# Query and key parts stacked straight from their tiles, the trip through memory left out

### What does this kernel compute?

```python
att = jnp.einsum('bhqd,bkd->bhqk', q, k) * scale            # self-attention, one k and v for all heads
att = jax.nn.softmax(jnp.where(causal[None, None, :, :], att, -jnp.inf), axis=-1)
x = _layernorm(x + merge(jnp.einsum('bhqk,bkd->bhqd', att, v)) @ w_proj)

q = _rmsnorm((x @ Wq).reshape(B, L, H, hd).transpose(0, 2, 1, 3), q_gamma)
k = _rmsnorm(k_of(ctx @ Wkv), k_gamma)
attn = jax.nn.softmax(jnp.einsum('bhld,bhmd->bhlm', q, k) * scale, axis=-1)
x = _layernorm(x + merge(jnp.einsum('bhlm,bhmd->bhld', attn, v)) @ Wproj)

w = (weights >= 0.0) * 2.0 - 1.0
x = _layernorm(x + jnp.clip(jnp.einsum('bsi,oi->bso', x, w) * scale + bias, -MAX_VAL, MAX_VAL))
```

### What does the change do?

The spill buffers and their transfers go. Each part is copied from its tile to its slots as soon as that part is written: two transfers (one a chunk of 128 partitions) for each of six slots, twelve transfers of 64 KB for each of the three sets of parts. The part tiles are doubled. The weights are queued in two later groups with semaphores of their own. All lists of ORDER are written anew.

```diff
-Q_RUNS = ((0, 0, 3), (3, 0, 2), (5, 0, 1))
-K_RUNS = ((0, 0, 1), (1, 0, 1), (2, 0, 2), (4, 1, 2))
+Q_SLOTS = ((0, 3, 5), (1, 4), (2,))
+K_SLOTS = ((0, 1, 2), (3, 4), (5,))
...
     "SP": """
-qXspill@5 kXstack@5 qXstack@5 mS@3 qSstack@2 mX@5 kXspill@4 store@8 qSspill@1 loadX loadR@3 loadC@3
+loadR@4 kXstack:0@5 kXstack:1@5 qXstack:0@5 kXstack:2@5 qXstack:1@5 qXstack:2@5 mS@3 store@8 weights:1@3 loadC@3
+qSstack:0@2 qSstack:1@2 qSstack:2@2 weights:0@2 mX@5 loadX
...
     "PE": """
-kv:1@4 maxX:0@5 maxX:1@5 qkS:0@3 qkS:1@3 maxX:2@5 t2X@6 maxX:3@5 maxX:4@5 maxX:5@5 t3X@6 qkS:2@3 maxX:6@5 qkS:3@3
-maxX:7@5 qkS:4@3 maxX:8@5 qkS:5@3 qkS:6@3 qkS:7@3 x1T@4 maxX:9@5 maxX:10@5 qkS:8@3 maxX:11@5 qkS:9@3 qkS:10@3
-maxX:12@5 maxX:13@5 qkS:11@3 q@4 maxX:14@5 maxX:15@5 kvS@1 kX@4 vT@2 mX@5 pvS:0@3 pvS:1@3 maxS:0@2 qkX:0@5 qkX:1@5
-t1S:0@3 qkX:2@5 maxS:1@2 qkX:3@5 maxS:2@2 qkX:4@5 qkX:5@5 maxS:3@2 t1S:1@3 qkX:6@5 maxS:4@2 qkX:7@5 qkX:8@5 qX@4
-qkX:9@5 maxS:5@2 qkX:10@5 pvX:0@5 qkX:11@5 x2T@6 qkX:12@5 t2S@3 qkX:13@5 maxS:6@2 maxS:7@2 qkX:14@5 maxS:8@2 qkX:15@5
-ffn@6 maxS:9@2 maxS:10@2 t3S@3 maxS:11@2 pvX:1@5 qS mS@2 kv:0@3 t1X:0@5 t1X:1@5
+qkX:11@5 qkX:12@5 maxS:8@2 x2T@6 qkX:13@5 maxS:9@2 qkX:14@5 qkX:15@5 pvX:0@5 qX@4 maxS:10@2 ffn@6 maxS:11@2 t3S@3 mS@2
+pvX:1@5 kv:0@3 qS t1X:0@5 kv:1@3 maxX:0@4 maxX:1@4 qkS:0@2 qkS:1@2 t1X:1@5 maxX:2@4 qkS:2@2 qkS:3@2 maxX:3@4 qkS:4@2
+t2X@5 maxX:4@4 maxX:5@4 qkS:5@2 qkS:6@2 maxX:6@4 t3X@5 qkS:7@2 qkS:8@2 maxX:7@4 qkS:9@2 maxX:8@4 maxX:9@4 maxX:10@4
+qkS:10@2 qkS:11@2 maxX:11@4 pvS:0@2 maxX:12@4 x1T@3 maxX:13@4 maxX:14@4 maxX:15@4 q@3 mX@4 kvS vT@1 kX@3 pvS:1@2
+maxS:0@1 maxS:1@1 qkX:0@4 qkX:1@4 qkX:2@4 maxS:2@1 t1S:0@2 maxS:3@1 qkX:3@4 qkX:4@4 qkX:5@4 maxS:4@1 t1S:1@2 qkX:6@4
+maxS:5@1 qkX:7@4 maxS:6@1 qkX:8@4 qkX:9@4 maxS:7@1 qkX:10@4 t2S@2
...
     "DVE": """
...
+maxS:2@1 t1S:0@2 ln2@5 maxS:3@1 maxS:4@1 t1S:1@2 maxS:5@1 maxS:6@1 maxS:7@1 qN@3 maxS:8@1 maxS:9@1 kXLow@3 ln3@6
+qXRest@3 fBias@5 maxS:10@1 maxS:11@1 qLow sum1@2 qXLow@3
...
-        partS = sb("partS", [P, PARTS, DC, T], BF16)
+        partS = [sb(f"partS{j}", [P, PARTS, DC, T], BF16) for j in range(2)]
...
-        partX = {n: sb(n + "_parts", [P, PARTS, DC, T], BF16) for n in "kq"}
+        partX = {n: [sb(f"{n}_parts{j}", [P, PARTS, DC, T], BF16) for j in range(2)] for n in "kq"}
...
-            def spilling(tag, parts):
-                def emit(b, k):
-                    sp.wait_ge(signal[tag + "_low"], done(b, tag + "_low"))
-                    if b >= 1:
-                        sp.wait_ge(signal[tag + "_stacked"], done(b - 1, tag + "_stacked"))
-                    sp.dma_start(spill[tag].rearrange("a c p t -> p (a c) t"),
-                                 parts[:, :, :, :].rearrange("p a c t -> p (a c) t"))\
-                        .then_inc(signal[tag + "_spilled"], 16)
-                return emit
-
-            def stacking(tag, runs, dst, scores):
-                def emit(b, k):
+            def stacking(tag, parts, slots, dst, scores):
+
+                def emit(b, part):
                     if b >= 1:
                         sp.wait_ge(signal[scores], done(b - 1, scores))
-                    sp.wait_ge(signal[tag + "_spilled"], done(b, tag + "_spilled"))
-                    src = spill[tag].rearrange("a c (e h) t -> (a c e) h t", h=H)
-                    for slot, part, n in runs:
-                        sp.dma_start(dst[slot * HD:(slot + n) * HD, :, :], src[part * HD:(part + n) * HD, :, :])\
-                            .then_inc(signal[tag + "_stacked"], 16)
+                    ready = tag + ("_high", "_mid", "_low")[part]
+                    sp.wait_ge(signal[ready], done(b, ready))
+                    for slot in slots[part]:
+                        for c in range(DC):
+                            row = slot * HD + c * HC
+                            sp.dma_start(dst[row:row + HC, :, :], parts[b % 2][:, part, c, :])\
+                                .then_inc(signal[tag + "_stacked"], 16)
                 return emit
...
+            sp.dma_start(wkvx[:, :, :], wkv.rearrange("(c p) n -> p c n", p=P)).then_inc(wkv_in, 16)
+
+            def load_weights(b, k):
+
+                if b:
+                    return
+                if k == 0:
+                    for dst, src in ((qg, q_gamma), (kg, k_gamma)):
...
+                    for dst, src in ((wp, w_proj), (wqx, wq)):
+                        sp.dma_start(dst[:, :, :], src.rearrange("(c p) n -> p c n", p=P)).then_inc(proj_in, 16)
+                else:
+                    for dst, src in ((wpx, wproj), (wf, ffn_wT)):
+                        sp.dma_start(dst[:, :, :], src.rearrange("(c p) n -> p c n", p=P)).then_inc(late_in, 16)
```

More of the change, by code:

```diff
@@ L34 @@
 MAX_S, MAX_X = 12, 16
-SET_UP_AT = 8
 ORDER = {
     "SP": """
-qXspill@5 kXstack@5 qXstack@5 mS@3 qSstack@2 mX@5 kXspill@4 store@8 qSspill@1 loadX loadR@3 loadC@3
+loadR@4 kXstack:0@5 kXstack:1@5 qXstack:0@5 kXstack:2@5 qXstack:1@5 qXstack:2@5 mS@3 store@8 weights:1@3 loadC@3
+qSstack:0@2 qSstack:1@2 qSstack:2@2 weights:0@2 mX@5 loadX
 """,
     "PE": """
-kv:1@4 maxX:0@5 maxX:1@5 qkS:0@3 qkS:1@3 maxX:2@5 t2X@6 maxX:3@5 maxX:4@5 maxX:5@5 t3X@6 qkS:2@3 maxX:6@5 qkS:3@3
-maxX:7@5 qkS:4@3 maxX:8@5 qkS:5@3 qkS:6@3 qkS:7@3 x1T@4 maxX:9@5 maxX:10@5 qkS:8@3 maxX:11@5 qkS:9@3 qkS:10@3
@@ L51 @@
 """,
     "ACT": """
[L53 to L56, removed]
+expX:5@5 expX:6@5 expX:7@5 expX:8@5 expX:9@5 expX:10@5 expX:11@5 expX:12@5 expX:13@5 kXMid@4 x2T@6 t2S@3 expX:14@5
@@ L57 @@
+kHigh@1 expX:15@5 qX@4 qXMid@4 otX:0@5 mS@2 otX:1@5 kv:0@3 qS kv:1@3 expS:0@2 expS:1@2 expS:2@2 expS:3@2 t2X@5
+expS:4@2 expS:5@2 kSq@3 expS:6@2 expS:7@2 expS:8@2 expS:9@2 x1T@3 expS:10@2 expS:11@2 kMid@1 qMid mX@4 q@3 otS:0@2
+qSq@3 kX@3 kvT vS@1 otS:1@2 expX:0@4 expX:1@4 expX:2@4 expX:3@4 expX:4@4
 """,
     "DVE": """
-maxX:4@5 maxX:5@5 sum2@6 maxX:6@5 ln1@4 maxX:7@5 maxX:8@5 maxX:9@5 maxX:10@5 maxX:11@5 maxX:12@5 maxX:13@5 kN@4
-maxX:14@5 maxX:15@5 qSum@4 mX@5 stats2@6 kXRest@4 kLow@2 qLow@1 kXLow@4 maxS:0@2 t1S:0@3 maxS:1@2 maxS:2@2 qN@4
@@ L61 @@
-aggr2@6 maxS:3@2 t1S:1@3 ln3@7 qXRest@4 ln2@6 maxS:4@2 qXLow@4 maxS:5@2 maxS:6@2 maxS:7@2 maxS:8@2 fBias@6 maxS:9@2
-fClip@6 fSum@6 sum1@3 maxS:10@2 kRest@1 maxS:11@2 stats3@6 stats1@3 mS@2 qRest t1X:0@5 t1X:1@5 aggr3@6 aggr1@3
-maxX:0@4 maxX:1@4 maxX:2@4 maxX:3@4 kSum@3
+fClip@6 stats1@3 mS@2 setFfn@4 aggr1@3 fSum@6 stats3@6 kRest@1 qRest t1X:0@5 maxX:0@4 maxX:1@4 t1X:1@5 maxX:2@4
+maxX:3@4 maxX:4@4 maxX:5@4 maxX:6@4 kSum@3 setGamma@2 sum2@5 maxX:7@4 ln1@3 maxX:8@4 maxX:9@4 maxX:10@4 maxX:11@4
@@ L64 @@
+maxX:12@4 maxX:13@4 maxX:14@4 maxX:15@4 kN@3 mX@4 kLow@1 stats2@5 aggr2@5 qSum@3 kXRest@3 aggr3@6 maxS:0@1 maxS:1@1
+maxS:2@1 t1S:0@2 ln2@5 maxS:3@1 maxS:4@1 t1S:1@2 maxS:5@1 maxS:6@1 maxS:7@1 qN@3 maxS:8@1 maxS:9@1 kXLow@3 ln3@6
+qXRest@3 fBias@5 maxS:10@1 maxS:11@1 qLow sum1@2 qXLow@3
 """,
     "POOL": """
-mask:5@1 rsQ@2 rstd2@4 vX:0@2 vX:1@2 rstd1@1 rstd3@4 mask:0 rsK@1 mask:1 mask:2 mask:3 mask:4
+vX:0@2 vX:1@2 rstd1@1 mask:0 mask:1 mask:2 rsK@1 mask:3 mask:4 mask:5 rstd2@3 rstd3@4 rsQ@1
@@ L106 @@
     "qS_high": 1, "qS_mid": 1, "qS_low": 1, "kS_high": 1, "kS_mid": 1, "kS_rest": 1, "kS_low": 1,
-    "qS_spilled": 16, "kX_spilled": 16, "qX_spilled": 16,
-    "qS_stacked": 16 * len(Q_RUNS), "qX_stacked": 16 * len(Q_RUNS), "kX_stacked": 16 * len(K_RUNS),
+    "qS_stacked": 16 * SLOTS * DC, "qX_stacked": 16 * SLOTS * DC, "kX_stacked": 16 * SLOTS * DC,
     "maxS_high": 1, "maxX_high": 1, "maxS_stacked": 32, "maxX_stacked": 32,
@@ L125, in decoder_program @@
 def decoder_program(nc, xT_d, x_d, ctxT_d, w_q, w_kv, w_proj, wq, wkv, wproj, q_gamma, k_gamma, ffn_wT, ffn_scale,
-                    ffn_bias, out, spill):
+                    ffn_bias, out):
     es = ExitStack()
@@ L218, in decoder_program @@
         wa_in = sem("wa_in")
-        weights_in = sem("weights_in")
+        wkv_in = sem("wkv_in")
+        gammas_in = sem("gammas_in")
+        proj_in = sem("proj_in")
+        late_in = sem("late_in")
         ones_set = sem("ones_set")
@@ L248, in __getitem__, with run @@
                 return self.bank[at]
[L250 to L253, removed]
+        def run(engine, steps):
+            for step, k, b in program_of(engine):
                 steps[step](b, k)
-        n_weights = 16 * (5 + 2 * DC + 2)
         block = es.enter_context(nc.Block())
@@ L266, in _ @@
                 .then_inc(signal["cT_in"], 16)
[L267 to L274, removed]
+            sp.dma_start(wkvx[:, :, :], wkv.rearrange("(c p) n -> p c n", p=P)).then_inc(wkv_in, 16)
[5 more added lines that the diff above has]
+                        for c in range(DC):
+                            sp.dma_start(dst[:, c:c + 1],
+                                         src[c * HC:(c + 1) * HC].unsqueeze(1).to_broadcast([HC, H]))\
+                                .then_inc(gammas_in, 16)
+                    for dst, src in ((wp, w_proj), (wqx, wq)):
[3 more added lines that the diff above has]
```

(68 more changed lines are left out.)

### What does the profiler show before the change?

One profiled execution on the slowest core, in us unless ns is written; L12 is line 12 of the kernel. 1 busy time (PEld: TensorE's weight loads), 2 busy tenths in 40 slices (PEclk: granted clock), 3 DMA queues, 4 the chain that ended last, 5 costly groups with the idle time before them and its releaser, 6 DMA issues. The chain is left out here.

```text
span 767.6 us, 15792 instructions
## 1 busy us (share of the span) xinstructions
PE 679.6 (89%) x5488; PEld 467.1 (61%) x5504; DVE 578.3 (75%) x1193; ACT 426.4 (56%) x865; POOL 324.8 (42%) x301
## 2 busy tenths in 40 slices
PE   3788789999999999999999999999999998966683
PEld 2454557676767666676767676766666675543342
DVE  3543687888979797989888888979797988584623
ACT  1246267674838474756667584838475756634040
POOL 1025453544527180908263544627181808251001
PEclk9889799999999999999999999999999999987675
DMA  6232545353545446372726263545536360605000
GB/s 194 60 90 44 140 79 147 74 145 62 146 84 138 105 99 146 65 179 43 188 55 163 56 161 68 150 94 138 106 94 136 75 134 18 150 18 121 29 1 27
DMA packets 68094, 77.18 MB, mean 101 GB/s; under 512 B 8112, under 2 KB 63152, under 8 KB 63408
## 3 DMA queue, kind: packets, MB, share of 16 engines
q1 hardware_dynamic: 68016, 76.18, 42.2%
HBM read 52.56 MB, written 23.07 MB: 99 GB/s over the span
## 5 line engine op out<-in xcount | busy, mean ns | idle before, releaser
L831 DVE TENSOR_REDUCE peakX<-work 128x2 f32<-128x512 f32 x256 | 159.4, 680 | 21.4 <-PE work L434 21.4
L702 ACT ACTIVATE ptX<-score 128x512 f32<-128x512 f32 x256 | 140.2, 602 | 13.7 <-PE score L471 12.1
L694 ACT ACTIVATE ptS<-score 128x512 f32<-128x512 f32 x192 | 103.4, 625 | 28.2 <-PE score L457 27.5
L1041 POOL TENSOR_SCALAR_AFFINE_SELECT ptS<-ptS 128x512 f32<-128x512 f32 (+1 forms) x96 | 83.2, 894 | 59.5 <-ACT ptS L694 59.5
L471 PE MATMUL score<-qaX,kaX 98*128 98x256 bf16 x512 | 92.3, 283 | 9.0 <-DMA qaX<-negX 6.4
L434 PE MATMUL work<-kaX,qaX 96*128 96x256 bf16 x512 | 87.4, 278 | 12.0 <-DMA qaX<-spill_qX 6.9
L817 DVE TENSOR_REDUCE peakS<-work 128x2 f32<-128x512 f32 x128 | 83.7, 680 | 18.7 <-PE work L415 18.7
L1054 POOL TENSOR_TENSOR q_rsq<-q_msq,halfpow 128x32 f32<-128x32 f32 x16 | 86.9, 5432 | 2.3
L1054 POOL TENSOR_TENSOR k_rsq<-k_msq,halfpow 128x32 f32<-128x32 f32 x16 | 86.9, 5432 | 2.3
L1064 POOL COPY vaX<-kvraw 128x256 f32<-128x256 f32 x32 | 12.5, 419 | 178.2 <-PE out_bank L510 178.2
L1072 POOL TENSOR_SCALAR ve<-mv 128x2 f32<-128x2 f32 x48 | 10.8, 225 | 177.4 <-DVE mv L927 177.4
(11 more groups left out here) (117 smaller groups left out, 1346.5 us busy)
## 6 DMA issues: line engine op xcount, KB each, us to landing
kaX<-spill_kX SPq DMA_DIRECT2D x32, 256.0 KB, 4.8
spill_qS<-partS SPq DMA_DIRECT2D x16, 384.0 KB, 4.0
qaS<-spill_qS SPq DMA_DIRECT2D x16, 384.0 KB, 4.6
spill_kX<-k_parts SPq DMA_DIRECT2D x16, 384.0 KB, 2.8
spill_qX<-q_parts SPq DMA_DIRECT2D x16, 384.0 KB, 2.7
qaX<-spill_qX SPq DMA_DIRECT2D x16, 384.0 KB, 7.0
xT<-in_xT SPq DMA_DIRECT2D x16, 256.0 KB, 4.0
ctxT<-in_ctxT SPq DMA_DIRECT2D x16, 256.0 KB, 4.0
```

Of the source, the lines that this page charges most:

```text
L694: act.activation(dst.rearrange("p h q -> p (h q)"), score_of(b, "S", c)[:, :], ACT.Exp, scale=SCALE)\
L702: act.activation(ptX[:, kt, h:h + 2, :].rearrange("p h q -> p (h q)"), score_of(b, "X", c)[:, :], ACT.Exp, scale=SCALE).then_inc(signal["e ...
L831: dve.tensor_reduce(top[:, t, h:h + 2], w[:, :].rearrange("p (h k) -> p h k", h=2), AX.X, ALU.max).then_inc(w.drained, 1)
L1041: pool.affine_select(out=pt, in_=pt, compare_op=ALU.is_ge, fill=0.0, base=0, pattern=[[0, heads], [1, P]], channel_multiplier=-1).then_inc ...
```

### How long did it take before?

| | before |
|---|---|
| median time (lowest to highest) | 769.77 us (769.62 to 769.86) |
| the profiled execution's own time | 769.42 us |
| its span in the trace | 767.6 us |
| PE (TensorE) busy | 679.6 us, 89% |
| DVE (VectorE) / ACT (ScalarE) / POOL (GpSimd) busy | 75% / 56% / 42% |
| PE busy in each 40 us from 180 to 580 us | 38.64 to 38.70 us |
| PE busy, 0 to 100 us / 660 to 768 us | 71.17 us / 71.32 us |
| DMA moved | 77.18 MB, 68,094 packets |
| spill_qS, spill_kX, spill_qX: issue to landing | 4.0, 2.8, 2.7 us (384 KB each) |
| qaX read back, three transfers: issue to landing | 7.0, 7.9, 8.2 us |

### What happened to the run time?

The kernel now needs 42.6% more time.

The changed kernel took 1100.63 us (median of four runs, 1090.71 to 1114.49) against 769.69 us. The longest of the four, which is also the profiled one (1114.49 us, a span of 1112.6 us), ran at a lower mean granted clock than the others (0.804 against 0.813 to 0.817) and is left out of the ratio: 1.426 times as long (95% interval 1.422 to 1.430).

A forecast was written before the change was run, and what follows sets the result against it. TensorE was taken to bound the steady part, so only its idle time and fill and drain latency could be won: 769.8 - 12 - 5 - 2 = 750.8 us, predicted as 751 us, 8 chances in 10 between 738 and 768.

The forecast's parts named there:

- the new lists and the shorter way: Forecast gains: about 12 us less TensorE idle in the middle, 5 us in the fill and 2 us in the drain.
- the sum that let the cross stacks come in time: Between one set's last cross scores and the next's first maximum: 24 issues plus landing, 13 us, fit TensorE's about 16 us.
- The issue price: On the cross stacks' path: 0.43 us an issue, from seven taking 3.03 us, so 24 take about 10.4 us.
- The landing: After the last of the 24 issues: 2 to 3 us for the last transfer to land.
- The work in the gap: Work the new list leaves TensorE between last cross scores and next first maximum: about 16 us, added up from its timeline.
- The rival that was named: Slower packets or issues: maxima wait some 3 us in 16 sets, 48 us, about 799 us; slower by over 0.2%: 0.14.
- The gain of the lists: Whole kernel: 19 us won, from 12 us in the middle, 5 us in the fill and 2 us in the drain.
- The wait for the bank of the self-attention values: In the middle, the values' second half waits 0.81 us for its bank's copy-out, 12.9 us over all sets; nearly all goes.
- the wait for the second input: In the fill, the second set's first matmul waits 5.1 us for its input behind the weights.

### Why was the prediction wrong?

The forecast was 751 us: 19 us won by the new lists and the shorter way, and nothing lost, since the stacks (the six slots of parts that one score matmul reads) would just come in time. Measured were 1100.63 us against 769.69.

**The main cause.** Each of the 64 KB transfers writes 8 neighbouring partitions, and its packets hold each other up there: about 85 ns for 512 bytes, 62 GB/s while only such packets were in flight. TensorE waited 318.5 us for stacks, 7.9 us before. With the same transfers, bytes, packets and engines, and only the 8 rows set to every second partition, a packet took 30 ns, TensorE waited 102.6 us and the kernel took 871.6 us. So about 229 of the 331 us are the placing of the rows. In the run in which only the cross stacks were spread, TensorE's cross wait fell from 195.7 to 65.2 us, and the self wait stayed (122.8, 121.3 us).

The Trainium skill points the same way: the page "SBUF — State Buffer", section "Door 1: The DMA port swizzle", says that four neighbouring partitions share one of 16 ports, of about 27 GB/s each. By it 8 neighbouring rows have two ports, an estimate of 54 GB/s; the trace shows 62, somewhat more. That the groups are of just four partitions no run here shows.

**The second cause.** Even with spread rows the 24 issues of the two cross stacks, 0.67 us each, take 16.0 us of SP's queue, and TensorE has less work than that between the last cross score of one set and the first maximum of the next: 14.6 us (with every second row the issues began at 468.09 us, and TensorE stood from 482.65). So spreading the rows leaves about 102 us over the kernel before. By the profiled executions this is 94.7 us more waiting for stacks and 35.0 us more TensorE time, less 27.5 us that the rest won. With half of the transfers left out as well the waits were 11.6 us and the kernel took 743.3 us.

**The step that failed.** It is the sum that let the cross stacks come in time: "24 take about 10.4 us; with 2 to 3 us for the last to land that is 13 us", against about 16 us of work for TensorE. All three terms were off, and the same way. The issue price was taken from read-backs, 48 or fewer rows of 8 KB each (0.43 us); a 64 KB transfer cut into 512-byte packets cost 0.66 us in the first stack, with an empty queue, and 0.67 us after it; with the data behind, the 24 issues of a set in the middle took 18.3 us. The landing was taken as a fixed 2 to 3 us, for which no row was named (the table of the kernel before had 7.0 to 8.2 us for a read-back into the same stack); it was 10.4 us after the last issue, because the data had fallen behind the issues. The work in the gap was 14.6 us. The sum was 28.7 us (542.95 to 571.61) for 13.

**The rival that was named**, as the strongest way to a slower kernel, was that the 512-byte packets or the issues run slower than assumed, at 3 us a set and 799 us in all. Both happened. The rival was sized too small, 12.2 us a set for the cross stacks, did not say why the packets would be slow, and left out two things. The self stack has the same fault, 7.7 us a set, and was not in the sum at all. And TensorE's granted clock fell in the waits: it was at 0.50 of full speed (the 1.2 GHz level) from 565 to 570 us, after the engine had stood since 557.5 us. On average the self maximum matmuls, the first work after a wait, took 353 ns for 276 and the cross ones 317 for 278, and TensorE's busy time rose by 64 us in all.

**The account**, by the two profiled executions (345.0 us apart): 318.5 - 7.9 = 310.6 us more waiting for stacks and 64.1 us more TensorE time, less 29.7 us that the rest won. The kernel with spread rows and half the transfers was 25.4 us faster than the kernel before, which is near that rest.

**What was right.** The gain of the lists, as far as it is shown: 19 us forecast, 25 us measured with spread rows and half the transfers. No kernel with these lists and whole stacks in time was run. Part of the gain was not in the forecast: in the profiled executions TensorE was busy 9.3 us less (670.3 us for 679.6). The wait for the bank of the self-attention values and the wait for the second input are gone, and with stacks in time a turn takes 40.0 us instead of 41.24.

**What was tried and did not hold.** That the transfers were slow because each runs on 8 of the 16 DMA engines. They do run on 8: the closing packets count 8 a transfer. With 16 rows a transfer they run on 16, and the kernel took 865.1 us, where 8 engines with spread rows took 871.6. The Trainium skill, "DMA: Bandwidth & Descriptors", section "Why a DMA increments its semaphore by 16 and not by 1", gives the rule: the number of engines is the largest up to 16 that divides the outermost size on both sides. The counts agree, 8 for 8 rows and 16 for 16, but it was not what cost the time here.

Left open: why an issue of these transfers takes 0.67 us (0.64 us with 16 rows a transfer). Issuing from a second queue was not tried.

### What carries over to other kernels?

Before a trip through memory is replaced by direct moves, look at how many different partitions each move writes at once, and not only at bytes saved: here the kernel that moved 58 MB took longer than the one that moved 77 MB. Rows of a stack whose order is free (a sum over rows does not mind) can be set apart, so that one transfer spreads over more partitions. Then count the issues against the gap in which a single buffer must be refilled, at a price taken from a transfer of the same shape.

### What did the runs show of the hardware?

- 8 engines with the rows 2 partitions apart already kept up with SP's issues, 98 GB/s; rows 12 apart cut TensorE's cross wait no further than from 70.1 to 65.2 us, and 16 engines (865.1 us), and 16 rows 6 apart (868.0 us), gave next to nothing more.
- An issue of 64 KB in 512-byte packets costs 0.64 to 0.67 us of SP's queue, whether the rows were spread or not, as long as the data keep up; with the data behind, six issues took 6.12 us. The read-back of up to 48 rows of 8 KB cost 0.43 us.
- 512-byte packets are not slow in themselves: about 85 ns into 8 neighbouring partitions, about 30 ns into every second one (estimates from DMA share and rate).
